# The lead-in state of slab 0: exponentials and short scans in place of products and a sum

**Profiler page.** One profiled execution on the slowest core, in us unless ns is written; L12 is line 12 of the kernel. 1 busy time (PEld: TensorE's weight loads), 2 busy tenths in 40 slices (PEclk: granted clock), 3 DMA queues, 4 the chain that ended last, 5 costly groups with the idle time before them and its releaser, 6 DMA issues.

```text
span 648.8 us, 7678 instructions; the slowest of 8 cores (645.7 to 648.8 us)
## 1 busy us (share of the span) xinstructions
PE 429.7 (66%) x1750; PEld 176.0 (27%) x1784; DVE 619.9 (96%) x357; ACT 515.6 (79%) x586; POOL 375.1 (58%) x326
## 2 busy tenths in 40 slices
PE   1564654643657675665797978797796879776762
PEld 1542110110112121233332323242242424232210
DVE  3898999999999999999999999999999999999993
ACT  2676889898999999787687887977786987986870
POOL 2756978699765797896256654544243554741320
PEclk9977765565759778978898998999898999999977
DMA  8899035643474226296325351553536351336997
GB/s 215 217 216 296 6 89 155 201 139 98 130 185 107 81 65 164 69 214 138 82 66 131 101 135 49 120 99 65 98 66 98 65 114 49 86 70 90 145 204 203
DMA packets 36300, 79.81 MB, mean 123 GB/s; under 512 B 11424, under 2 KB 11680, under 8 KB 36256
## 3 DMA queue, kind: packets, MB, share of 16 engines
q1 hardware_dynamic: 28480, 56.11, 27.9%
q0 software_dynamic: 7488, 23.07, 24.5%
q10 hardware_dynamic: 288, 0.14, 0.1%
HBM read 68.82 MB, written 23.07 MB: 142 GB/s over the span
## 4 chain that ended last, share of the span: by engine, by line
DVE 31%; ACT 27%; issue 22%; PE 14%; POOL 2%; DMA 1%; DVEq 1%; ACTq 0%; POOLq 0%
DVE grot L555 28%; ACT abar L696 15%; PE yp L961 4%; PE F L920 2%; PE F L935 2%; ACT sq L731 2%; PE F L889 2%; PE F L944 2%; ACT cos_bf L722 1%; ACT sq L736 1%; DMA sq<-xin 1%; PE F L877 1%; ACT y_st L717 1%; ACT delta L683 1%; DVE bn L483 1%
## 5 line engine op out<-in xcount | busy, mean ns | idle before, releaser
L696 ACT ACTIVATE abar<-delta,nega 128x1024 f32<-128x1024 f32 (+1 forms) x288 | 292.8, 1044 | 55.3 <-DVE grot L555 54.0
L555 DVE TENSOR_TENSOR_SCAN grot<-abar,gcar,vps 128x1024 bf16<-128x1024 f32 (+1 forms) x153 | 293.4, 1993 | 1.0 <-ACT abar L696 0.8
L961 PE MATMUL yp<-grot,dgr 128*128 128x512 bf16 x496 | 179.1, 435 | 164.8 <-DVE grot L555 137.8
L555 DVE TENSOR_TENSOR_SCAN grot<-abar,win,vps 128x1024 bf16<-128x1024 f32 (+1 forms) x122 | 257.8, 2181 | 1.7 <-ACT vps L703 1.3
L961 PEld LDWEIGHTS yp<-grot,dgr 128*128 128x128 bf16 x512 | 44.1, 102 | 275.6 <-issue 254.5
L1146 POOL TENSOR_TENSOR sq<-sq 128x512 f32<-128x512 f32 x32 | 44.9, 1404 | 63.3 <-ACT sq L731 63.3
L889 PE MATMUL F<-xnbf,wd_bf 128*128 128x512 bf16 x238 | 69.2, 416 | 5.2 <-ACT sq L731 3.7
L1126 POOL COPY gcar<-grot 128x2 bf16<-128x2 bf16 x80 | 24.0, 300 | 80.5 <-DVE grot L555 80.3
L1151 POOL TENSOR_TENSOR xh<-xh,sq 128x512 f32<-128x512 f32 x32 | 42.0, 1313 | 47.5 <-ACT sq L738 46.9
L920 PE MATMUL F<-cos_bf,xnbf 128*128 128x512 bf16 x171 | 52.9, 437 | 8.1 <-ACT sq L731 5.3
L920 PE MATMUL F<-sin_bf,xnbf 128*128 128x512 bf16 x175 | 44.9, 379 | 0.1
(11 more groups left out here) (134 smaller groups left out, 582.0 us busy)
## 6 DMA issues: line engine op xcount, KB each, us to landing
dgr<-dgm POOLq DMA_DIRECT2D x16, 512.0 KB, 6.8
xh<-xin SPq DMA_DIRECT2D x32, 256.0 KB, 4.1
out<-xh SPq DMA_DIRECT2D x32, 256.0 KB, 2.7
out<-obuf POOLq DMA_DIRECT2D x16, 512.0 KB, 7.2
wo_st<-xin SPq DMA_DIRECT2D x8, 512.0 KB, 11.5
y_st<-xin SPq DMA_DIRECT2D x6, 512.0 KB, 5.9
obuf<-xin SPq DMA_DIRECT2D x5, 512.0 KB, 10.8
xn<-xkeep SPq DMA_DIRECT2D x10, 256.0 KB, 2.9
```

Source lines behind the costliest of these rows:

```text
L555: e.tensor_tensor_scan(out=grot[:, g + c0:g + c1], data0=abar[:, ab + c0:ab + c1], data1=v, initial=first, op0=ALU.mult, op1=ALU.add).then ...
L696: e.activation(out=abar[:, ab + c0:ab + c1], in_=delta[:, par + c0:par + c1], func=AF.Exp, scale=nega[:, dt * NST + n:dt * NST + n + 1]).t ...
L961: t = e.matmul(yp[:, a:a + 512], dgr[:, (s % 2) * 2048 + n * P:(s % 2) * 2048 + (n + 1) * P], grot[:, g + a:g + a + 512], start=(n == 0), ...
```

**Old kernel.**

| | before |
|---|---|
| median of 3 runs | 649.71 us |
| span of the profiled execution | 648.8 us |
| spans of the 8 cores in it | 645.7 to 648.8 us |
| VectorE (DVE) busy | 619.9 us, 96% |
| ScalarE (ACT) busy | 515.6 us, 79% |
| TensorE (PE) busy | 429.7 us, 66% |
| GpSimd (POOL) busy | 375.1 us, 58% |

**Task.**

```python
def step(state, inp):                       # one token; state is [channel, 16]
    x_t, delta_t = inp
    dt = delta_t[:, :, None]
    a_bar = jnp.exp(-dt * a_pos[None])
    state = a_bar * state + dt * b_param[None] * x_t[:, :, None]
    return (state, state.sum(-1))
...
xn = _layernorm(x, axis=-1)
delta = jax.nn.softplus(jnp.einsum('btd,ed->bte', xn, Wd) + bd)
a_pos = jax.nn.softplus(a_log) + 0.0001
...                                         # y: the scan of step over the 16384 tokens
attn = jnp.einsum('btd,ed->bte', y, Wo) + bo
real = jnp.einsum('bti,io->bto', xn, jnp.cos(theta + theta_noise))
imag = jnp.einsum('bti,io->bto', xn, jnp.sin(phi + phi_noise))
out = x + attn + jnp.sqrt(real * real + imag * imag)
```

**Change tried.** Before, a scan forms the running sum of the window's delta, two products with the 16 decay rates and two exponentials form the decay from every window token to the end, two products weigh them with delta times x, and a sum over the 128 tokens gives the 16 states. After, delta and x of the window are read in reverse, so in the order of time. ScalarE makes the decay of each token, `exp(nega * delta)`, with one activation for each of the 16 states, in four groups of four. VectorE runs four scans over 4x128 tokens each, where a decay of zero at the first token of each state separates the states, and copies the last token of each state into `win`. The statistics of tiles 5 and 6 move from between the first scans of slab 0 to between the lead-in's scans, and so does the `rstd` of tile 5 on ScalarE. The statistics of tiles 7 and 8, and all later means and `rstd`, come two or one steps of slab 0 earlier.

```diff
--- before.py
+++ after.py
@@ -217,7 +217,7 @@
         vps = psum("vps")
         F = [psum("F0"), psum("F1")]
 
-        l_one, l_x, l_v, l_sum = vps[:, 0:P], vps[:, P:2 * P], vps[:, 2 * P:3 * P], vps[:, 512:513 + P]
+        l_x, l_v4 = vps[:, 0:P], vps[:, 512:1024]
 
         ld_cst = semaphore("ld_cst")
         ld_acl = semaphore("ld_acl")
@@ -241,13 +241,13 @@
         cv_set = semaphore("cv_set")
         zr_set = semaphore("zr_set")
         lead0 = semaphore("lead0")
+        lscan = semaphore("lscan")
         csum = semaphore("csum")
         wred = semaphore("wred")
         bns = semaphore("bns")
         bna = semaphore("bna")
         nmr = semaphore("nmr")
         na_set = semaphore("na_set")
-        prd_d = semaphore("prd_d")
         vmul = semaphore("vmul")
         vpl = semaphore("vpl")
         vcp = semaphore("vcp")
@@ -504,21 +504,19 @@
                 e.tensor_tensor(out=vps[:, c0:c1], in0=delta[:, par + c0:par + c1],
                                 in1=xn_slab(s, c0, c1), op=ALU.mult).then_inc(vmul, 1)
 
-            def lead_product(h):
-                e.tensor_tensor(out=aw3[:, 8 * h:8 * h + 8, :],
-                                in0=l_sum[:, 0:P].unsqueeze(1).broadcast_to([P, 8, P]),
-                                in1=nega[:, 8 * h:8 * h + 8].unsqueeze(2).broadcast_to([P, 8, P]),
-                                op=ALU.mult).then_inc(prd_d, 1)
-
-            def lead_v(h):
-                e.wait_ge(wexp, h + 1)
-                e.tensor_tensor(out=aw3[:, 8 * h:8 * h + 8, :], in0=aw3[:, 8 * h:8 * h + 8, :],
-                                in1=l_v.unsqueeze(1).broadcast_to([P, 8, P]),
-                                op=ALU.mult).then_inc(lead0, 1)
-
-            def lead_sums():
-                e.wait_ge(lead0, 5)
-                e.tensor_reduce(out=win[:, 0:NST], in_=aw3, op=ALU.add, axis=mybir.AxisListType.X).then_inc(wred, 1)
+            def lead_scan(g):
+
+                e.wait_ge(wexp, g + 1)
+                if g == 0:
+                    e.wait_ge(lead0, 2)
+                    e.wait_ge(zr_set, 2)
+                a = aw[:, 512 * g:512 * g + 512]
+                e.tensor_tensor_scan(out=a, data0=a, data1=l_v4, initial=0.0,
+                                     op0=ALU.mult, op1=ALU.add).then_inc(lscan, 1)
+
+            def lead_last():
+                e.wait_ge(lscan, 4)
+                e.tensor_copy(out=win[:, 0:NST].unsqueeze(2), in_=aw3[:, :, P - 1:P]).then_inc(wred, 1)
 
             def sum_lead(s):
                 e.wait_ge(wf2, s)
@@ -563,8 +561,7 @@
             e.memset(cvals[:, 1:2], 1e-5).then_inc(cv_set, 1)
             e.memset(cvals[:, 2:3], -1.0).then_inc(cv_set, 1)
             e.memset(dtw[:, :, 0:1], 0.0).then_inc(zr_set, 1)
-            e.memset(l_one, 1.0).then_inc(zr_set, 1)
-            e.memset(l_sum[:, 0:1], 0.0).then_inc(zr_set, 1)
+            e.memset(aw3[:, :, 0:1], 0.0).then_inc(zr_set, 1)
             stats(0)
             neg_mean(0)
             stats(1)
@@ -578,28 +575,27 @@
             stats(4)
             neg_mean(3)
             e.wait_ge(xev_a, 1)
-            e.tensor_copy(out=l_x, in_=xnw[:, 0:P]).then_inc(lead0, 1)
+            e.tensor_copy(out=l_x, in_=xnw[:, P - 1::-1]).then_inc(lead0, 1)
             e.wait_ge(wspL, 1)
-            e.wait_ge(zr_set, 3)
-            e.tensor_tensor_scan(out=l_sum[:, 1:P + 1], data0=l_one, data1=dt0[:], initial=0.0,
-                                 op0=ALU.mult, op1=ALU.add).then_inc(lead0, 1)
-            e.wait_ge(lead0, 2)
-            e.wait_ge(na_set, 1)
+            e.wait_ge(lead0, 1)
+            e.tensor_tensor(out=l_v4.rearrange("q (r t) -> q r t", r=4), in0=dt0[:].unsqueeze(1).broadcast_to([P, 4, P]),
+                            in1=l_x.unsqueeze(1).broadcast_to([P, 4, P]), op=ALU.mult).then_inc(lead0, 1)
             neg_mean(4)
-            lead_product(0)
-            lead_product(1)
-            e.tensor_tensor(out=l_v, in0=dt0[:], in1=l_x, op=ALU.mult).then_inc(lead0, 1)
-            e.wait_ge(lead0, 3)
-            lead_v(0)
-            lead_v(1)
-            lead_sums()
+            lead_scan(0)
+            stats(5)
+            lead_scan(1)
+            stats(6)
+            lead_scan(2)
+            lead_scan(3)
+            lead_last()
+            neg_mean(5)
             vmult(0, 0, 512, 1, 0)
             for n in range(NST):
                 scan_state(0, n)
-                if 1 <= n <= 4:
-                    neg_mean(4 + n)
-                if n <= 3:
-                    stats(5 + n)
+                if 1 <= n <= 3:
+                    neg_mean(5 + n)
+                if n <= 1:
+                    stats(7 + n)
             vmult(0, 512, T, 2, 0)
             for u in range(1, NU):
                 p, s, c0, c1 = UNITS[u]
@@ -642,7 +638,7 @@
             def lead_delta_0():
                 e.wait_ge(wmm, 1)
                 e.wait_ge(ld_cst, 16)
-                e.activation(out=dt0[:], in_=job_buf(("V", 0))[:, 0:P], func=AF.Exp,
+                e.activation(out=dt0[:], in_=job_buf(("V", 0))[:, P - 1::-1], func=AF.Exp,
                              bias=bdc_s[:, 0:1]).then_inc(wspE, 1)
                 e.wait_ge(wspE, 1)
                 e.activation(out=dt0[:], in_=dt0[:], func=AF.Ln, bias=1.0).then_inc(wspL, 1)
@@ -656,10 +652,14 @@
                 e.wait_ge(wspE, 8)
                 e.activation(out=dtw[:, :, 1:P + 1], in_=dtw[:, :, 1:P + 1], func=AF.Ln, bias=1.0).then_inc(wspL, 1)
 
-            def lead_exp_0(h):
-                e.wait_ge(prd_d, h + 1)
-                e.activation(out=aw3[:, 8 * h:8 * h + 8, :], in_=aw3[:, 8 * h:8 * h + 8, :],
-                             func=AF.Exp).then_inc(wexp, 1)
+            def lead_exp_0(g):
+
+                if g == 0:
+                    e.wait_ge(wspL, 1)
+                    e.wait_ge(na_set, 1)
+                for n in range(4 * g, 4 * g + 4):
+                    t = e.activation(out=aw3[:, n, 1:P], in_=dt0[:, 1:P], func=AF.Exp, scale=nega[:, n:n + 1])
+                t.then_inc(wexp, 1)
 
             def lead_exp(s):
                 e.wait_ge(prd, s)
@@ -809,19 +809,22 @@
             rstd_of(3)
             lead_delta_0()
             rstd_of(4)
+            lead_exp_0(0)
             evict_x(2)
-            lead_exp_0(0)
+            lead_exp_0(1)
             evict_x(3)
-            lead_exp_0(1)
+            lead_exp_0(2)
             evict_x(4)
+            rstd_of(5)
+            lead_exp_0(3)
             sp_exp(0, 0, 512, yp[:, 0:512], 1)
             sp_ln(0, 0, 512, 1)
             for n in range(NST):
                 abar_exp(0, n)
                 if 6 <= n <= 9:
                     evict_x(n - 1)
-                if 4 <= n <= 7:
-                    rstd_of(1 + n)
+                if 4 <= n <= 6:
+                    rstd_of(2 + n)
                 if n == 12:
                     sp_exp(0, 512, T, yp[:, 512:1024], 2)
                     sp_ln(0, 512, T, 2)
@@ -1093,7 +1096,7 @@
                                 op=ALU.mult).then_inc(prd, 1)
 
             def lead_mul(s):
-                e.wait_ge(wexp, s + 2)
+                e.wait_ge(wexp, s + 4)
                 e.tensor_tensor(out=aw3, in0=aw3, in1=xnw[:, s * P:(s + 1) * P].unsqueeze(1).broadcast_to([P, NST, P]),
                                 op=ALU.mult).then_inc(wml, 1)
```

**Estimate beforehand.** The prediction took the kernel around the change as bound by a relay, then by VectorE. Its terms, +0.3 - 2.9 + 1.2, summed to -1.4 us, perhaps -1.9; it forecast 648.2 us, 646.5 to 650.0 with 8 in 10.

**Effect.** The edit hardly moved the run time (-0.22%).

| | before | after |
|---|---|---|
| median of 20 runs | 649.96 us | 648.55 us |
| ratio, with its 95% interval | | 0.9978 (0.9969 to 0.9987) |
| span of the profiled execution | 648.8 us | 646.1 us |
| VectorE busy | 619.9 us | 617.6 us |
| ScalarE busy | 515.6 us | 517.7 us |

The kernel is 0.22% faster, about 1.4 us; the interval leaves 0.8 to 2.0 us. The spans of the two profiled executions differ by 2.7 us, but 1.30 of that is the first tile's arrival: VectorE's first statistics start at 8.71 us before and at 7.41 after. Times in the two traces are therefore compared from that start on.

The account below looks back on a forecast made before the run.

Parts of the forecast that it names:

- Two statistics leave the scans: Slab 0: two statistics of 1.5 us are gone from between VectorE's scans, 2.9 us less.
- The first scan 0.3 us later: Lead-in: VectorE's last scan waits for the last exponentials, ends near 30; slab 0's first scan comes about 0.3 us later.
- 1.2 us given back at the mean of tile 8: Slab 0, after the fourth scan: rstd ready near 40.4, scan ends near 39.1, so 1.2 us is given back.
- The relay behind slab 0 follows the scans: Behind slab 0's scans: VectorE's 2.19 us wait for warm-up matmuls, ScalarE and GpSimd moves along with the scans.
- The danger that was named: Sixteen exponentials before the evictions delay slab 0's first and thirteenth scans by 1.2 us each: 650.7 us; slower given 0.08.

**Why the prediction was right.**

The forecast of 1.4 us less and the measured 1.4 us agree, and the mechanism behind the large term was right. That the numbers agree so closely is in part luck: the interval of the measurement is 0.8 to 2.0 us, and two terms of the sum were off in opposite directions (a first scan 0.3 us later, where it came 0.1 sooner, and nothing lost to the evictions, where it was 0.2 in the mean of the cores). In the traces the gain by the end of slab 0's first unit is 1.7 us. (The forecast time, 648.2 us, is 1.5 below the 649.7 of before and not 1.4; the sum would give 648.3.)

**Two statistics leave the scans, 2.9 us less: right.** The main cause of the gain is that two of the four statistics left VectorE's gapless row of scans for a lead-in that had to wait for ScalarE's delta anyway. The stretch between the two products of slab 0 is 26.31 us before; with both statistics gone and no new wait it is 23.36 (in the kernel with both later waits removed, described below), a difference of 2.95 us against the forecast 2.9. With the lead-in's new form alone, and the statistics where they had been, the kernel took 0.9994 of the time of before (0.9983 to 1.0006): VectorE had 1.9 us less to do in the lead-in (busy 6.41 us against 8.27), and stood idle for 3.49 us in the lead-in instead of 1.74. The changed kernel has 0.24 us of idle time left there on its slowest core. With the old form and the statistics moved into it the first product came 1.6 us later and the stretch shrank by as much: 0.9990 (0.9982 to 0.9999). So the form makes the room and the move uses it. In the traces each alone has the second product 0.2 us sooner, and both together 1.7. The times by themselves are less sharp: their intervals allow up to 1.1 us for the form alone and 0.1 to 1.2 for the move alone.

**The first scan 0.3 us later: wrong, the term should have been about zero.** The first product of slab 0 starts 22.2 us after the first statistics (mean of the cores) where it was 22.3; on the slowest core the lead-in ended 0.1 us after delta was ready (28.99 and 28.89 us), and on five cores the last short scan waited 0.3 to 0.8 us for its exponentials. The sixteen exponentials were put at 0.27 us each, 4.4 in all; they took 5.1, and still fitted, since ScalarE's wait for the last matmul shrank from 2.02 to 0.38 us.

**1.2 us given back at the mean of tile 8: right as a wait, not as its price.** The mean of tile 8 needs an `rstd` that ScalarE makes late, and VectorE waits 1.14 or 1.15 us for it on every core. The Trainium skill, "PSUM — Partial Sum Buffer", section "Engine vs sequencer instructions", says that VectorE's queue is strictly first in, first out. The trace agrees: the scan behind the mean had its exponential since 32.15 us and started at 39.51, after a mean of one column. But with the mean put one scan later, so that this wait is gone, the kernel took 0.9974 of the time of before, within the error of 0.9978, and 0.75 to 1.68 us of waiting stood ahead of the tenth and eleventh scans instead.

**Left out of the sum: the evictions.** The forecast took the scans after the mean to follow each other as before. They do on five of eight cores; on three, 0.31 to 0.62 us are lost before the eleventh scan. Its exponential stands on ScalarE behind the eviction of tile 8 (the copy of the transposed tile out of PSUM), which ends a chain: the eviction of tile 5, GpSimd's cast of it, the normalizations of tiles 7 and 8 behind that cast, and two rounds of transposes. VectorE's lead comes too late to hurry this chain. The eviction of tile 5 (37.40) stands behind an exponential that waits for the third scan (35.43 to 36.68), and up to the third scan nothing is won, since two statistics still stand ahead of it: it starts 6.37 us after the first product, and started 6.36 after it before (36.74 - 30.38):

```profile
36.74 1.25 DVE L555 TENSOR_TENSOR_SCAN grot<-abar,win,vps 128x512 bf16<-128x512 f32 x1
```

GpSimd's timeline of the changed kernel:

```profile
38.54 1.04 POOL L1066 CAST xnbf<-xn 128x1024 bf16<-128x1024 f32 x1 [3.14 <-ACT xn L636]
39.52 0.18 POOL L1129 COPY gcar<-grot 128x2 bf16<-128x2 bf16 x1
39.69 1.19 POOL L1073 TENSOR_SCALAR wo_st<-wo_st,rstd,negmr 128x1024 f32<-128x1024 f32 x1
40.83 1.03 POOL L1066 CAST xnbf<-xn 128x1024 bf16<-128x1024 f32 x1
41.84 1.19 POOL L1073 TENSOR_SCALAR y_st<-y_st,rstd,negmr 128x1024 f32<-128x1024 f32 x1
```

GpSimd stood idle for 3.14 us in front of a cast while tile 7's mean, which its next normalization needs, had been ready since 36.79 us (36.60 and 0.19). With the later mean of tile 8 and these normalizations moved ahead of the casts, the kernel took 0.9953 of the time of before (0.9940 to 0.9965; 647.07 us beside 650.30): the whole 2.95 us arrive. So two constraints held the rest back, and taking the first away alone won nothing; taking away only the second was not tried; by the lines the wait of 1.14 us for the `rstd` would have stayed, since nothing in front of that `rstd` would have moved.

**The relay behind slab 0 follows the scans: right.** VectorE waits 2.20 us there for a chain of matmuls, ScalarE and GpSimd, as before, on every core of every trace of this study within 0.1 us, and what was won by the second product reaches the end: with both constraints gone, 3.15 us by the second product in the trace and 3.1 by the measured ratio.

**The danger that was named did not come as named.** It was that sixteen exponentials in front of the evictions hold the first scan and, through the evictions of tiles 5 to 8, the thirteenth, by 1.2 us each. The eviction of tile 4 and delta kept their places (delta 20.07 us after the first statistics, 20.09 before). The evictions did hold a scan, but the eleventh, by 0.62 us at most, and for other reasons: GpSimd's order and, on the three cores concerned, longer transposes. With GpSimd's order changed, the same sixteen exponentials held no scan of slab 0.

**What to carry to other kernels.**

Less work on the busiest engine is not less time: here 1.9 us less work for VectorE, in a lead-in that waits for another engine, won nothing that could be measured. But the idle time it leaves can be filled with work from a stretch that has no gaps; count the gain there. When one wait is found in the way, ask what would stop the engine next if it were gone: here the second constraint took all of the 1.14 us that the first gave up, and removing both brought about twice the gain of the change (3.1 us against 1.4, in the traces 3.15 against 1.67). On an engine that works in order, a tiny operation (a mean of one column) placed before its input is ready holds everything behind it, as the 1.14 us at the mean of tile 8 show.

**What the runs showed of the hardware.**

- Splitting two exponentials over 128x1024 (2.1 us together) into sixteen over 128x127 cost 5.1 us, 0.32 each, for nearly the same number of elements. Four scans over 128x512 took 4.8 us, each nearly twice a product of that size (1.21 against 0.70 us; to the start of the next instruction 1.14 against 0.61). The Trainium skill, "DVE: opcode table, instruction layouts, handler registers and perf-mode slots", section "6. Datapath and trigger behaviour", says that the built-in scan runs at half throughput; the trace agrees, as far as a ratio of 1.7 to 1.9 on 512 elements can show it.
- The same eight transposes took 1.06 us on one core and 1.81 on another of the same execution, at a granted clock of 1.00 and of 0.59 (2.4 GHz, and mostly 1.2 GHz). Where the eviction behind them has no slack, the stretch of slab 0 differs by 0.7 us between cores: 24.53 on those whose transposes of tiles 7 and 8 took 2.1 us in all, 24.95 to 25.24 on those where they took 3.0 to 3.2. Before, the stretch was the same on all eight within 0.01.
